# Two-layer image network on one core: input stage in 64x64 quarters, later frequency taps, and window loads in two transfers

**Profile.** The page is one execution under the profiler, slowest core; times in us unless marked ns, Lnnn a source line. Parts: engine busy times, 40 slices in busy tenths (PEclk is TensorE's granted clock), DMA queues, the critical chain, the costliest instruction groups (busy, mean ns, idle before and its releaser), DMA issues. The chain is left out here.

```text
span 10553.0 us, 172939 instructions
## 1 busy us (share of the span) xinstructions
PE 9722.9 (92%) x58588; PEld 6783.8 (64%) x58588; DVE 7438.7 (70%) x10978; ACT 6438.1 (61%) x10839; POOL 3044.5 (29%) x2693
## 2 busy tenths in 40 slices
PE   8999998998999799999999999999788788889999
PEld 3338996345666477777777777677677677744444
DVE  7772223794444377777777878788799888878887
ACT  6770001666777566565555656665455588878887
POOL 5660000147888200000000000000244344445555
PEclk9999999999999799999999999999899999999999
DMA  5553333469999889888888989898444433368887
GB/s 168 170 170 83 78 78 85 133 197 287 312 311 309 223 218 223 220 218 220 219 218 218 223 218 220 218 227 210 120 161 161 157 148 152 154 184 224 224 224 202
DMA packets 1483978, 2053.46 MB, mean 195 GB/s; under 512 B 116336, under 2 KB 1223536, under 8 KB 1429616
## 3 DMA queue, kind: packets, MB, share of 16 engines
q1 hardware_dynamic: 1483120, 2042.41, 70.6%
HBM read 1195.16 MB, written 779.67 MB: 187 GB/s over the span
## 5 line engine op out<-in xcount | busy, mean ns | idle before, releaser
L1643 DVE SCALAR_TENSOR_TENSOR conv_ffn()_acc<-conv_ffn()_t,all_w,conv_ffn()_acc 128x1024 f32<-128x1024 f32 x2048 | 2509.8, 1276 | 125.8 <-ACT conv_ffn()_acc L1589 125.8
L2001 POOL TENSOR_TENSOR line_attention(row,)_sq<-line_attention(row,)_ct 128x512 f32<-128x512 f32 x256 | 266.1, 1040 | 4493.1 <-ACT line_attention(row,)_ct L1928 4491.1
L1506 PEld LDWEIGHTS psum<-conv_ffn()_win,conv_ffn()_bands 120*96 120x96 f32 x8448 | 1041.0, 171 | 227.4 <-issue 194.7
L1506 PE MATMUL psum<-conv_ffn()_win,conv_ffn()_bands 120*96 120x128 f32 x8448 | 1140.1, 287 | 10.7 <-DMA conv_ffn()_win<-scratch_t 10.7
L1503 PE MATMUL psum<-conv_ffn()_win,conv_ffn()_bands 108*96 108x256 f32 (+1 forms) x3840 | 990.3, 394 | 26.0 <-ACT conv_ffn()_made L1598 26.0
L1598 ACT ACTIVATE conv_ffn()_made<-psum 96x256 f32<-96x256 f32 (+2 forms) x1344 | 500.7, 378 | 749.2 <-PE psum L1506 457.5
L1503 PEld LDWEIGHTS psum<-conv_ffn()_win,conv_ffn()_bands 108*96 108x96 f32 (+1 forms) x3840 | 627.1, 173 | 368.9 <-issue 238.1
L2353 POOL TENSOR_TENSOR ffn()_lo<-ffn()_z,ffn()_stack 64x512 fp32r<-64x512 f32 x512 | 688.8, 1345 | 582.6 <-DVE ffn()_stack L2392 563.4
L653 PE MATMUL psum<-conv_qk,gram()_g 128*128 128x128 f32 x6144 | 756.1, 280 | 10.2 <-DMA gram()_g<-scratch_glob 10.2
L1516 PE MATMUL psum<-all_w,conv_ffn()_h 128*128 128x64 f32 x4096 | 600.9, 310 | 173.2 <-DVE conv_ffn()_h L1654 170.9
L1516 PEld LDWEIGHTS psum<-all_w,conv_ffn()_h 128*128 128x128 f32 x4096 | 585.9, 226 | 219.8 <-DVE conv_ffn()_h L1654 211.7
(11 more groups left out here) (320 smaller groups left out, 22990.8 us busy)
## 6 DMA issues: line engine op xcount, KB each, us to landing
scratch_d<-conv_ffn()_made SPq DMA_DIRECT2D x1024, 96.0 KB, 4.3
conv_ffn()_zx<-scratch_z SPq DMA_DIRECT2D x256, 325.0 KB, 5.9
conv_ffn()_win<-scratch_t SPq DMA_DIRECT2D x640, 121.9 KB
scratch_z<-project_out()_z SPq DMA_DIRECT2D x128, 520.0 KB, 6.3
conv_ffn()_zy<-scratch_z SPq DMA_DIRECT2D x128, 520.0 KB, 6.5
scratch_t<-conv_ffn()_wide SPq DMA_DIRECT2D x128, 520.0 KB, 4.5
scratch_t<-conv_ffn()_wide SPq DMA_DIRECT2D x256, 260.0 KB, 6.2
gram()_g<-scratch_glob SPq DMA_DIRECT2D x256, 258.0 KB, 3.9
```

The source lines that it names most:

```text
L1506: last = pe.matmul(out[:, HW2 * j:HW2 * j + HW2], bands_sb[0:40 * count, matrix], win[0:40 * count, HP * j + e:HP * j + e + HW2], start=(e ...
L1643: dve.scalar_tensor_tensor(acc, window(s, o, t), w("dw3")[:, t:t + 1], acc, ALU.mult, ALU.add).then_inc(s_tap, 1)
```

**Timings so far.**

| what | from the profile |
|---|---|
| TensorE, VectorE, ScalarE, GpSimd busy over the span | 92%, 70%, 61%, 29% |
| input stage, 100 to 400 us: TensorE / VectorE / ScalarE / GpSimd busy of 300 us | 277.18 / 225.25 / 222.40 / 194.21 us |
| the same stretch: ScalarE instructions, granted clock, DMA share | 389, 0.99, 0.58 |
| end of the input stage | about 820 us |
| convolution stage | about 3560 to 7450 us |
| convolution stage, 4000 to 7000 us: TensorE / VectorE / ScalarE busy of 3000 us | 2853.22 / 2367.13 / 1810.62 us |
| the same stretch: granted clock, DMA share | 0.94, 0.90 |
| 4500 to 5500 us (33 strips): TensorE waits for `h` | 38.4 us, 33 times |
| the same stretch: VectorE waits for the frequency matmul / for the inverse one | 150.9 us in 66 times / 58.2 us in 33 times |
| 5000 to 5300 us: SyncE's waits, all lines together | 42.3 us |

**Computes.**

```python
t = conv1x1(layernorm(x), in_proj)            # input stage: 64 -> 64 channels
local, glob = split(t)                        # 32 + 32
g = sigmoid(conv1x1(relu(conv1x1(glob, gate_w1, gate_b1)), gate_w2, gate_b2))   # only its mean is used
# local branch (needs the mean of local), channel attention on glob, output projection, x = x + ...
t = conv1x1(layernorm(x), ffn_in)             # convolution stage: 64 -> 256 channels
x1, x2 = t[:, :192], t[:, 192:]
d1 = dwconv3x3(x1); x_gate, x1_2 = d1[:, :128], d1[:, 128:]
x2 = dwconv5x5(x2)
y = conv1x1(gelu(x_gate) * concat([x1_2, x2]), ffn_out)
y = irfft2(rfft2(patches_8x8(y)) * fft_W)     # then x = x + y
```

**Patch.** Three things are changed.

1. In the input stage, the centre and the projection are done for two tiles at once by four matmuls of 64x64, each on one half of the rows and one half of the columns; the halves of every second tile are swapped by the centre and swapped back by the projection. The copy from PSUM is one operation on 128 partitions instead of two on 64. The buffers are one deeper (4 for the centre and for `z`), the order of the work on TensorE and GpSimd is another, and the stores per four tiles are 8 instead of 6.
2. In the convolution stage, `weigh` follows taps 11 and 13 instead of 9 and 11, and `out` taps 14 and 15 instead of 13 and 15.
3. Each window is loaded by two transfers: the first 16 (3x3) or 32 (5x5) rows, then the last 2 or 8. For 3x3 windows the last two rows lie in another order in the buffer, and the band matrices are laid out for that.

The stage after the input stage gathers the sums of `local` by four small transfers instead of one transfer and one copy.

```diff
+            def center(j):
+                i = 2 * j
                 pe.wait_ge(x_in.sem_of(i // PACK), x_in.count(i // PACK))
                 if i >= NC:
-                    pe.wait_ge(s_scaled, i + 1 - NC)
-                pe.matmul(ps_center[i % NC][:, :], w("center"), x_sb[:, i // PACK % NX, i % PACK, :],
-                          start=True, stop=True).then_inc(s_center, 1)
+                    pe.wait_ge(s_scaled, i + 2 - NC)
+                for m in range(2):
+                    for d in range(2):
+                        last = pe.matmul(ps_center[(i + d) % NC][half(m ^ d), :], w("center", half(m))[:, half(m)],
+                                         x_sb[half(m), i // PACK % NX, i % PACK + d, :], start=True, stop=True)
+                last.then_inc(s_center, 1)
 
-            def proj(i):
-                pe.wait_ge(s_z, i + 1)
+            def proj(j):
+                i = 2 * j
+                pe.wait_ge(s_z, i + 2)
                 if i > 0:
                     pe.wait_ge(s_projc, i)
-                pe.matmul(ps_proj[:, :], w("in_projT"), z_sb[:, i % NZ, :], start=True, stop=True).then_inc(s_proj, 1)
+                if i % PACK == 0 and i > 0:
+                    pe.wait_ge(s_hidc, i // PACK)
+                for m in range(2):
+                    for d in range(2):
+                        last = pe.matmul(ps_proj[d][half(m ^ d), :], w("in_projT", half(m)), z_sb[half(m), (i + d) % NZ, :],
+                                         start=True, stop=True)
+                last.then_inc(s_proj, 1)
 
             def hidden(n):
                 pe.wait_ge(s_projc, PACK * (n + 1))
-                if n > 0:
-                    pe.wait_ge(s_hidc, n)
                 for t in range(PACK):
                     last = pe.matmul(ps_hid[32 * t:32 * t + 32, :].rearrange("p (r x) -> p r x", x=W),
-                                     w("gate1T", slice(64, P)), proj_sb[64:P, n % NO, :, t, 1:1 + W], start=True, stop=True)
+                                     w("gate1T"), proj_sb[:, n % NO, :, t, 1:1 + W], start=True, stop=True)
                 last.then_inc(s_hid, 1)
 
...
+            for j in range(n_tiles // 2 + 5):
+                if 0 <= j - 1 < n_tiles // 2:
+                    variance(2 * j - 2)
+                if j < n_tiles // 2:
+                    center(j)
+                if j >= 4 and j % 2 == 0 and j // 2 - 2 < n_packs:
+                    hidden(j // 2 - 2)
+                if 0 <= j - 1 < n_tiles // 2:
+                    variance(2 * j - 1)
+                if 0 <= j - 2 < n_tiles // 2:
+                    proj(j - 2)
+                if j >= 4 and j % 2 == 0 and j // 2 - 2 < n_packs:
+                    gate(j // 2 - 2)
...
@@ -550,10 +564,10 @@
                 pool.tensor_tensor(lo_sb[:, i % NC, :], square_sb[:, i % NC, :], hi_sb[:, i % NC, :].bitcast(F32),
                                    ALU.subtract).then_inc(s_lo, 1)
             for t in range(n_tiles + 2):
+                if t < n_tiles:
+                    square_lo(t)
                 if t >= 2:
                     affine(t - 2)
-                if t < n_tiles:
-                    square_lo(t)
 
         @block.vector
...
+                dve.wait_ge(s_proj, i // 2 + 1)
                 if i % PACK == 0 and n >= NO:
                     dve.wait_ge(stored.sem_of(n - NO), stored.count(n - NO))
                     dve.wait_ge(s_hid, n - NO + 1)
-                for rows, acc in ((slice(0, 64), k.local_sum[:, p, t:t + 1]), (slice(64, P), None)):
-                    src = ps_proj[rows, :].rearrange("p (r x) -> p r x", x=W)
-                    dst = proj_sb[rows, n % NO, :, i % PACK, 1:1 + W]
-                    if acc is not None:
-                        dve.tensor_scalar(dst, src, 0.0, 0.0, ALU.add, ALU.add, accum_out=acc)
-                    else:
-                        dve.tensor_copy(dst, src).then_inc(s_projc, 1)
+                dve.tensor_scalar(proj_sb[:, n % NO, :, i % PACK, 1:1 + W], ps_proj[i % 2][:, :].rearrange("p (r x) -> p r x", x=W),
+                                  0.0, 0.0, ALU.add, ALU.add, accum_out=k.local_sum[:, p, t:t + 1]).then_inc(s_projc, 1)
 
             def relu(n):
...
-            for t in range(n_tiles + 8):
-                if 0 <= t - 5 < n_tiles and (t - 5) % PACK == PACK - 1:
-                    relu((t - 5) // PACK)
-                if 0 <= t - 4 < n_tiles:
-                    copy(t - 4)
+            for t in range(n_tiles + 10):
+                if t >= 8 and t % PACK == 1 and t // PACK - 2 < n_packs:
+                    relu(t // PACK - 2)
+                if 0 <= t - 5 < n_tiles:
...
@@ -726,13 +735,14 @@
         @block.sync
         def _(sp):
             sp.wait_ge(s_pair, 1)
-            sp.dma_start(m_all[64:P, :], m_pair[:, 1:2]).then_inc(s_moved, 16)
-            sp.wait_ge(s_moved, 16)
+            for b in range(B):
+                sp.dma_start(m_all[HALF * b:HALF * b + HALF, :], m_pair[C * (b % 2):C * (b % 2) + HALF, b // 2:b // 2 + 1]
+                             ).then_inc(s_moved, 16)
+            sp.wait_ge(s_moved, 16 * B)
 
         @block.tensor
         def _(pe):
...
-                    src = threes(t23, b).rearrange("c (r x) -> c r x", x=ZP)[first:first + count, at + 1:at + 19, :].rearrange("c r x -> r c x")
-                    sp.dma_start(win_sb[0:18 * count, n % NW, :], src).then_inc(win_in.sem_of(n), 16)
+                    src = threes(t23, b).rearrange("c (r x) -> c r x", x=ZP)[first:first + count, at + 1:at + 19, :]
+                    sp.dma_start(win_sb[0:16 * count, n % NW, :], src[:, 0:16, :].rearrange("c r x -> r c x")
+                                 ).then_inc(win_in.sem_of(n), 16)
+                    sp.dma_start(win_sb[16 * count:18 * count, n % NW, :], src[:, 16:18, :]).then_inc(win_in.sem_of(n), 16)
                 else:
-                    src = fives(t23, b).rearrange("c (r x) -> c r x", x=ZP)[first:first + count, 2 * at:2 * at + 40, :].rearrange("c r x -> r c x")
-                    sp.dma_start(win_sb[0:40 * count, n % NW, :], src).then_inc(win_in.sem_of(n), 16)
+                    src = fives(t23, b).rearrange("c (r x) -> c r x", x=ZP)[first:first + count, 2 * at:2 * at + 40, :]
+                    sp.dma_start(win_sb[0:32 * count, n % NW, :], src[:, 0:32, :].rearrange("c r x -> r c x")
+                                 ).then_inc(win_in.sem_of(n), 16)
+                    sp.dma_start(win_sb[32 * count:40 * count, n % NW, :], src[:, 32:40, :].rearrange("c r x -> r c x")
+                                 ).then_inc(win_in.sem_of(n), 16)
 
             def store_made(n):
                 kind, first, count, _ = BAND_GROUPS[n % n_groups]
@@ -1678,10 +1691,10 @@
                     if r >= 1:
                         if n in (2, 4):
                             hidden(r - 1, n // 2 - 1)
-                        elif n in (9, 11):
-                            weigh(r - 1, n // 2 - 4)
-                        elif n in (13, 15):
-                            out(r - 1, n // 2 - 6)
+                        elif n in (11, 13):
+                            weigh(r - 1, n // 2 - 5)
+                        elif n in (14, 15):
+                            out(r - 1, n - 14)
```

More of the change, by code:

```diff
@@ L85, in band_matrices @@
             for c, dx, dy, y in itertools.product(range(count), range(3), range(3), range(16)):
-                out[count * (y + dy) + c, at + size * dx + count * y + c] = dw3[2 * C + first + c, dy, dx]
+                out[count * (y + dy) + c if y + dy < 16 else 16 * count + 2 * c + y + dy - 16, at + size * dx + count * y + c] = dw3[2 * C + first + c, dy, dx]
         else:
@@ L147, in laid_out @@
     wi = a["L0_conv_in_proj_w"]
-    put("in_projT", blocks(2, wi[:HALF].T, wi[HALF:].T))
-    put("gate1T", blocks(2, a["L0_conv_gate_w1"].T), row=2 * HALF)
+    put("in_projT", np.concatenate([wi.T, wi.T]))
+    gate1 = np.zeros((2, C, 2, 16), f)
+    for m in range(2):
+        gate1[m, HALF:, m] = a["L0_conv_gate_w1"].T
+    put("gate1T", gate1.reshape(P, 32))
     put("gate1_b", column(a["L0_conv_gate_b1"], 8))
@@ L289, in layer0 @@
         self.freq_w = keep("freq_w", [P, C])
-        self.local_sum = keep("local_sum", [2 * HALF, 2, NPIX // TILE])
+        self.local_sum = keep("local_sum", [P, 2, NPIX // TILE])
         self.gate_sum = keep("gate_sum", [P, 4])
@@ L398, in project_in @@
     n_packs = n_tiles // PACK
-    NX, NZ, NO = 3, 3, 3
+    NX, NZ, NO = 3, 4, 3
+    half = lambda m: slice(C * m, C * m + C)
     x_sb = sb("x", [P, NX, PACK, TILE])
@@ L406, in project_in @@
     x_in = Slots(k.sem, "x", NX)
-    stored = Slots(k.sem, "stored", NO, per=6)
+    stored = Slots(k.sem, "stored", NO, per=8)
     s_pad, s_proj, s_projc, s_hid, s_hidc, s_gate, s_g1, s_g2, s_g3, s_g4 = [
         k.sem(n) for n in ("pad", "proj", "projc", "hid", "hidc", "gate", "g1", "g2", "g3", "g4")]
-    ps_proj, ps_hid, ps_gate = k.banks[4], k.banks[5], k.banks[6:8]
+    ps_proj, ps_hid, ps_gate = k.banks[5:7], k.banks[5], k.banks[7]
```

(83 more changed lines are left out.)

**Forecast.** ScalarE was to bound the input stage (110 us less) and SyncE's issuing the convolution stage at about 29.1 us a strip (150 us less): 10559 - 110 - 150 = 10300 us, range 10120 to 10440.

**Effect.** New time over old: 1.0467, so slower.

The changed kernel takes 11046.28 us (median of 4 runs, 11027.11 to 11058.96) against 10553.79 us before: a ratio of 1.0467, 95% interval [1.0447, 1.0487]. It is about 490 us slower, where 260 us less had been forecast.

What follows compares the result with a forecast made beforehand.

Steps and rivals of the forecast that it cites:

- 0.3 us a window for the split: Convolution stage, SyncE: loading a window in two transfers should cost 0.3 us more, and 10.5 windows put SyncE at 29 us.
- The other side: Convolution stage: each second window transfer costs a full 0.80 us, SyncE needs 34 us a strip, about 10930 us; slower 0.07.
- The taps: Convolution stage: product two taps later (2.55 us) cuts VectorE's wait and TensorE's 1.2 us a strip; stage 150 us less.
- the fall of the clock behind it: Convolution stage: after some waits clock falls to 0.50 for some 13 us, 1.5 us a strip; later taps can remove it.
- The input stage: Input stage: quarter matmuls serving two tiles free TensorE, ScalarE is the next bound, 3.18 to about 2.75 us a tile: 110 us less.
- Quarters on four parts of the array: Input stage: four quarter-size matmuls run together, giving TensorE back about 0.5 us a tile twice.

**Why the prediction was wrong.**

**Main cause.** The change made the kernel 490 us slower because SyncE, which issues every transfer of the convolution stage in program order, ran out of issue time. Each of 1344 windows came to need two issues instead of one. With the windows in one transfer and all else as changed, the kernel took 10350.79 us; with the two transfers kept but the second issued by the idle GpSimd, 10358.62 us; with the two transfers as the only change, 11116.82 us against 10544.08 us before. The same bytes in the same pieces cost nothing when another engine issued them, so it was the issuing and not the moving. With the change SyncE spends 33.0 us of each strip of 34.7 us on issuing, where it had spent 26.3 us of 30.3 us, and the stores, once issued, land sooner than before (2.5 us against 4.3 us).

**The step that failed.** The prediction knew that SyncE's queue could bind: it put SyncE at 26 us of issuing in a strip of 30.3 us, added 0.3 us a window for the split, and so came to 29 us, just under the strip. The 0.3 us was mis-sized. It is what two issues at the 0.56 us of a 96-row store cost above one of 0.80 us. For the first transfer that held (medians of 0.595 and 0.596 us). The second, with an eighth to a quarter of the rows, cost more and not less: it measured 0.793 us (12 or 14 rows) and 0.706 us (24 rows for most windows). Two issues cost 1.30 to 1.39 us where one had cost 0.80 to 0.81 us: 0.5 to 0.6 us a window more, 5.6 us a strip. The 26 us from before plus 5.6 us are 31.6 us with no room for waits, already more than the old strip of 30.3 us; what was measured is 34.7 us (144 operations of `out`, two a strip, in the 2500 us from 4500 us on). SyncE's waits divide the difference: they are 1.7 us a strip (49.0 us in 1000 us), so issuing takes 33.0 us. The last 1.4 us are not taken apart further: the sum counts medians, while single issues reach 1.4 to 2.0 us, and it leaves out the gaps between issues.

**The other side was named, with too small a chance.** The strongest way to be wrong was put as "each second transfer costs a full 0.80 us", with 10930 us and a chance of slower of 0.07. In kind that is what happened: the second transfers cost 0.71 and 0.79 us. In size it is partly luck: that sum left the first transfer at its old 0.80 us, while it fell to 0.60 us, and so came to 34 us of issuing a strip where 33.0 us were spent; it had no waits, and 1.7 us of them came on top. The window issues of the kernel before already held the warning: a load of 120 rows took 0.80 us and a store of 96 rows 0.56 us, so the duration did not follow the rows in any plain way, and no row showed an issue of few rows that was cheap. The slack was 4 us a strip on 10.5 windows, 0.4 us a window, and the term lay anywhere from 0.3 to 0.8 us: 0.07 was too little for that.

**The taps were right.** The step was: move the frequency product two taps later, and both TensorE's wait for the gated product and the fall of the clock behind it shrink. With one transfer a window the taps brought 129 us (10479.9 to 10350.79 us), where 150 us had been put on the stage. TensorE's wait for the product went from 39.8 to 27.0 us in 1000 us, not to 0; VectorE's wait at the frequency product went from 152.6 to 21.6 us and came back in part at the later sum with `x`, 57.8 to 138.6 us; and the granted clock rose from 0.94 to 0.98. With SyncE as the bound the same taps brought 9 to 17 us, which the noise of some 27 us does not tell from nothing: the changed kernel against the one with two transfers alone is 71 to 79 us faster, and the input stage has 62 us of that.

**The input stage was right in its mechanism and too large in size.** Quarters on four parts of the array do run together; this is the centre in the changed kernel from 300 to 600 us (busy us, mean ns | idle before):

```profile
L464 PE MATMUL psum<-project_in()_x,all_w 64*64 64x512 f32 x416 | 59.1, 636 | 16.0 <-DMA project_in()_x<-x 15.6
```

59.1 us for 104 tiles is 0.57 us a tile, where the full matmul took 1.04 us and 0.55 us had been reckoned (from a row whose pieces were 64x32, not 64x64; they took as long). Yet 110 us were forecast and 62 us came. The forecast set 2.75 us a tile against 3.18 us, and the 3.18 us was the end of the stage divided by its tiles, with the start of the kernel in it. The steady pace before was 97 tiles in 300 us, 3.09 us, and after it is 104 tiles, 2.88 us: 0.21 x 256 = 54 us; the other 8 us are not accounted for. So both terms were off, 3.18 for 3.09 us and 2.75 for 2.88 us. ScalarE is now the busiest engine beside TensorE, 243.92 of 300 us, and still waits 41.0 us in 300 us for the variance matmul, which stands behind a projection that waits for VectorE's `hid` (16.0 us, up to 5.2 us at a time).

**The split itself bought nothing.** Its first transfers have rows in multiples of 16 (64, 96 or 112), where the whole windows have 80, 108, 120 or 126. The Trainium skill, in DMA: Bandwidth & Descriptors, section Why a DMA increments its semaphore by 16 and not by 1, says that a transfer uses as many engines, up to 16, as divide the slowest sizes on both its sides; an estimate by that rule gives the old windows 9 or 10 of the 16 engines and the new first parts all 16. No trace here has the load of single DMA engines. The measured end of it is that kernels with one transfer and with two, the second by GpSimd, differ by 8 us in 10350.

**What to carry to other kernels.**

Count the issuing engine like any other: the sum of its issue durations per step against the step, from the timeline, since the busy table leaves issues out. Where that share is high (87% here before the change, 95% after), price a split transfer with two full issues unless a row shows that the second is cheaper, or give the second to an engine that has room. When every engine and the DMA share fall together, look at the queue that feeds them.

**What the runs showed of the hardware.**

In these runs a SyncE issue was not cheaper for being small. By their medians, loads of 12 or 14 rows took 0.793 us and those of mostly 24 rows 0.706 us; loads of 96 or 112 rows took 0.595 us, those of mostly 96 rows 0.596 us; whole windows of mostly 120 rows took 0.80 us and of 108 or 126 rows 0.81 us. The number of rows does not order them, and no run shows what does. GpSimd issued the small loads of 12 or 14 rows in 0.567 us and those of mostly 24 rows in 0.561 us.
